# Loading interpolation weights of a deformable convolution in several two-column pieces, in a four-layer convolution kernel

## The chip, the cores and the metric

The kernel runs on one core of one Trainium2 chip. The metric is the device time of one execution in microseconds (us), lower is better.

## The reference

The input is `x` of shape (32, 256, 14, 14) in float32. Four residual blocks follow each other, each of the form `x = x + block(groupnorm(x))` with 32 groups:

- L0: a bottleneck of three convolutions (1x1, 3x3, 1x1) whose weights are mixed for each sample from 8 experts by a sigmoid router.
- L1: an input projection, a depthwise convolution over the 196 tokens, a gather of the tokens in a permuted order, a selective scan (2 heads, 8 states), the gather back, gating and an output projection.
- L2: a deformable 3x3 convolution between two 1x1 convolutions with batch norms.
- L3: a bottleneck whose three convolutions are squared.

The change lies in L2. Its core, cut to what matters (`off` comes from a 3x3 convolution of the same activations):

```python
py = hh + ky + dy                 # row of each tap k at each pixel, float
px = ww + kx + dx
v00, v01, v10, v11 = gather(floor and floor+1 of py and px)   # 0 outside the image
val = v00*wy0*wx0 + v01*wy0*wx1 + v10*wy1*wx0 + v11*wy1*wx1
out = einsum('bckhw,ock->bohw', val, w)
```

Bilinear interpolation is a product of two hat functions: the weight of image pixel (u, v) for tap k and output pixel n is relu(1 - |py - u|) * relu(1 - |px - v|). The kernel uses that form, so no pixel is gathered there.

## The kernel before

The 32 samples go in 16 groups of G = 2. All constants and weights stay in SBUF. Each of the thirteen stages of a group (`STAGES`) is cut into steps, and each engine runs its steps of all groups in an order that is fixed when the kernel is built: `planned` sorts them by the due times in `PLAN` plus an offset for each group (`FROM`), so the stages of neighbouring groups lie beside each other on every engine. Every engine works through its list in order and waits for semaphores as it comes to them. Each Landed semaphore pair alternates between even and odd groups.

The deformable convolution is done so in one group (stages `f2`, `d2`):

1. TensorE spreads the offsets to 126 rows (9 taps times 14 positions) of 196 pixels, once for y and once for x. ScalarE turns them in place into hats: `c_hat[b]`, 126 x 2 x 196, for each sample b (L1125, L1130).
2. SyncE stores the x hats to `hat_dram[g % 2][b]`, 9 taps x (14 columns v x 196 pixels n) (L1796).
3. TensorE applies the tap weights to the activations before the interpolation; the result `c_z` goes out to `z_dram` (L1804, two stores of 1764 rows of 256 bytes) and comes back turned as `c_zt` with 126 rows (L1815).
4. SyncE loads the x hats back into `c_w[b]`, 126 x 14 x 196: the source is a tap's row, repeated for the 14 positions of y (a dimension of step 0). `load_hats` (L607 to L618) is called four times in a group: first columns 0 to 5 of both samples (h = 0: 126 rows of 4704 bytes), then, after the load of `c_zt`, columns 6 to 13 (h = 1: 126 rows of 6272 bytes), one sample after the other. `VSPLIT` holds the two ranges.
5. VectorE multiplies each of the four pieces with the y hats as soon as that piece has landed (L1586 to L1588, recorded as L1301).
6. TensorE sums over the 126 rows: 14 columns x 2 samples, in seven parts (L909 to L922). The first part waits for the h = 0 pieces and `c_zt`, the fourth for all four multiplies.

On VectorE the order around the multiplies is: the last layer's two steps of the group before (`d_o`, `x`), the copy `a_w`, the four multiplies `c_w`, the small steps of the group norm (`gm` to `a_am`), `a_m`, and then the gating `b_gate` of the next group's scan. On SyncE the order is: stores of the hats and of `c_z`, `load_hats` for (b0, h0) and (b1, h0), the load of `c_zt`, `load_hats` for (b0, h1); some 12 us later the two stores of `b_yt` to `y_turned` (the scan's result, L1786), `load_hats` for (b1, h1), the two stores of the output (L1821), and later the loads of the next stages. GpSimd's four indirect DMAs (L1263) wait for both stores of `b_yt` and gather its rows into `b_yp`; TensorE turns `b_yp` (L859), VectorE multiplies with the gate, GpSimd adds `b_res` (L1215), and the output projection `outw` follows on TensorE.

Of the kernel before, what the change touches and what calls it, by code (L numbers as in the profile page):

```python
# [13 lines left out]
BATCH, CH, HW = 32, 256, 14  # L14
N = HW * HW
G = 2
# [6 lines left out]
TAPS = 9  # L23
# [15 lines left out]
VSPLIT = (slice(0, 6), slice(6, HW))  # L39
# [306 lines left out]
def first(g):  # L346

    return g == 0
# [4 lines left out]
def build(nc, a, out, at98, at128, at_scan):  # L353
    ctx = ExitStack()
    with ctx:
        def sb(name, shape, kind=F32):
            return ctx.enter_context(nc.sbuf_tensor(name, shape, kind))
# [4 lines left out]
        def sem(name):  # L362
            return ctx.enter_context(nc.semaphore(name))
# [131 lines left out]
        c_w = [sb(f"c_w{b}", [TV, HW, N]) for b in range(G)]  # L495
# [18 lines left out]
        hat_dram = [nc.dram_tensor(f"hat_turned{j}", (G, TAPS, HW * N), F32).ap() for j in range(2)]  # L514
# [10 lines left out]
        def sig(name, per=1):  # L525
            return Signal(sem(name), per)
# [3 lines left out]
        def landed(name, per=16):  # L530
            return Landed([sem(f"{name}_{j}") for j in range(2)], per)
# [54 lines left out]
        z_out = [landed(f"z_out{m}") for m in range(2)]  # L586
        z_in = landed("z_in")
        hat_out = [landed(f"hat_out{b}") for b in range(G)]
        hat_in = [[landed(f"hat_in{b}_{h}") for h in range(2)] for b in range(G)]
        c_w_ok = sig("c_w", 2 * G)  # L590
        c_xb = sig("x_and_bias_c")

# [8 lines left out]
        def filled(eng, f, g, ring=R):  # L601
            eng.wait_ge(ring.filled(f, g), ring.full(f, g))
# [4 lines left out]
        def load_hats(sp, b, h, g):  # L607

            if h == 0:
                if b == 0 and g:  # L610
                    filled(sp, "acc", g - 1, H)
                if first(g):
                    sp.wait_ge(ranked, 1)
                sp.wait_ge(*hat_out[b].at(g))
            lo, hi = VSPLIT[h].start * N, VSPLIT[h].stop * N
            sp.dma_start(c_w[b][:, VSPLIT[h], :].rearrange("p v n -> p (v n)"),
                          hat_dram[g % 2][b][:, lo:hi].unsqueeze(1).to_broadcast([TAPS, HW, hi - lo]))\
                .then_inc(hat_in[b][h].sem(g), 16)  # L618

        block = ctx.enter_context(nc.Block())  # L620

# [1142 lines left out]
        def _(sp):  # L1764
# [42 lines left out]
            def d2(i, part, g):  # L1807
                if i == 0:
                    load_hats(sp, part, 0, g)
                if i == 2:  # L1810
                    load_hats(sp, part, 1, g)
                if i == 1:
                    for m in range(2):
                        sp.wait_ge(*z_out[m].at(g))
                    sp.dma_start(c_zt[:, :, :].rearrange("p b (v o) -> p b v o", o=MID),  # L1815
                                 z_dram[g % 2].rearrange("b t (y v) o -> (t y) b v o", v=HW)).then_inc(z_in.sem(g), 16)
# [115 lines left out]
```

## Time and profile before

| | us |
|---|---|
| median of 3 runs | 1047.15 |
| lowest and highest of them | 1043.2, 1052.07 |
| the profiled execution | 1048.19 |
| its span, first to last instruction | 1046.0 |
| TensorE busy in it | 935.8 |
| VectorE busy in it | 731.9 |

The profiled execution is 1.04 us above the median, and 2.2 us of it lie outside the span. Rows of the trace name a line of the kernel, an engine, an operation and `out<-in` by the program's names. L1301, L1309 and L625 are lines of helpers, so many operations share them. Engine names with a q (SPq) are the engine's sequencer, which issues DMAs. The mean granted clock of TensorE over the span is 0.971 of full speed.

### The profile page before, as it was taken

Reading aid. Unit: us, or ns where it says so; the run is one execution under the profiler, and the core shown is the slowest. Engines: PE = TensorE matmul, PEld = TensorE weight load, DVE = VectorE, ACT = ScalarE, POOL = GpSimd, SP = SyncE. Lnnn points to the kernel's source line nnn. Section 1 sums busy time; section 2 is a strip of 40 time slices with the busy share of each in tenths; the row PEclk is TensorE's granted clock in tenths of the full one; section 3 lists DMA queues with packets and bytes.
Section 4 is the critical chain, followed back from the end, with each engine's and each line's share of the span. In section 5 each row is a group of like instructions: output and inputs, shape, how many; then the busy total and the mean of one; then the engine's idle time right before and its main releaser. Section 6 shows DMA issues by size and latency. Waiting matters only on the chain.

```text
span 1046.0 us, 19785 instructions
## 1 busy us (share of the span) xinstructions
PE 935.8 (89%) x7460; PEld 635.9 (61%) x7460; DVE 731.9 (70%) x2047; ACT 550.1 (53%) x1155; POOL 362.4 (35%) x320
## 2 busy tenths in 40 slices
PE   3788988999999899999999999999999998887766
PEld 2555656666666566666666666666666665646454
DVE  2567377786878587878878687878787868756332
ACT  1143353756556474748475655657474747361412
POOL 3013433435251625344342525152524343342200
PEclk9889999999999999999999999999999999889998
DMA  9101153352626253544536262626353444426060
GB/s 220 37 8 44 40 141 121 85 177 75 184 75 178 70 169 108 145 128 116 161 94 188 76 190 72 182 79 168 96 164 113 128 130 118 147 64 189 15 207 16
DMA packets 116547, 123.33 MB, mean 118 GB/s; under 512 B 64802, under 2 KB 99750, under 8 KB 116454
## 3 DMA queue, kind: packets, MB, share of 16 engines
q1 hardware_dynamic: 107812, 105.45, 34.6%
q0 software_dynamic: 6144, 13.71, 4.6%
q10 hardware_dynamic: 2498, 2.91, 1.2%
q8 instruction: 60, 0.98, 0.4%
q14 instruction: 33, 0.27, 0.1%
HBM read 84.31 MB, written 37.73 MB: 117 GB/s over the span
## 4 chain that ended last, share of the span: by engine, by line
PE 30%; DVE 24%; issue 17%; POOL 13%; ACT 9%; DMA 5%; SPq 1%; ACTq 0%; POOLq 0%; DVEq 0%
PE ps L625 27%; DVE c_w L1301 4%; ACT y L986 3%; POOL rs L1215 3%; POOL b_ex L1215 3%; POOL b_cr L1215 2%; POOL b_yp L1263 2%; ACT L986 2%; POOL b_res L1215 2%; DVE y L1306 2%; DVE x L1309 2%; DVE st L1336 2%; DMA b_yp<-y_turned,b_to 2%; DVE b_xf L1309 1%; DVE y L1309 1%
## 5 line engine op out<-in xcount | busy, mean ns | idle before, releaser
L1263 POOL DMA_INDIRECT b_yp<-y_turned,b_to x64 | 90.3, 1411 | 271.5 <-DMA y_turned<-b_yt 256.9
L625 PE MATMUL ps<-y,inw 128*128 128x392 f32 x384 | 140.2, 509 | 1.3 <-DVE y L1306 1.3
L1215 POOL TENSOR_TENSOR rs<-ve,root 128x4 f32<-128x4 f32 x64 | 66.1, 1032 | 200.9 <-DVE ve L1305 200.4
L1336 DVE BATCH_NORM_STATS2 st<-x 128x6 f32<-128x196 f32 x256 | 73.7, 350 | 88.0 <-POOL x L1215 76.0
L1301 DVE TENSOR_TENSOR c_w<-c_w,c_hat 126x1176 f32<-126x1176 f32 (+1 forms) x64 | 97.8, 1580 | 11.2 <-DMA c_w<-hat_turned 11.2
L625 PE MATMUL ps<-c_w,c_zt 126*64 126x196 f32 x896 | 88.7, 345 | 11.6 <-DVE c_w L1301 6.9
L625 PEld LDWEIGHTS ps<-y,inw 128*128 128x128 f32 x384 | 70.6, 194 | 46.4 <-issue 6.8
L625 PE MATMUL ps<-w,a_S 128*32 128x384 f32 (+2 forms) x1280 | 81.6, 392 | 7.5 <-DVE a_S L1309 5.7
L625 PE MATMUL ps<-c 128*128 128x256 f32 (+1 forms) x284 | 86.7, 442 | 0.0
L986 ACT ACT_TABLE_LOAD x50 | 64.2, 1283 | 37.5 <-PE ps L625 36.7
L625 PEld LDWEIGHTS ps<-c_w,c_zt 126*64 126x64 f32 x896 | 63.8, 142 | 31.8 <-issue 14.3
L1237 POOL DMA_INDIRECT x_turned<-b_xt,b_to x64 | 63.2, 987 | 35.2 <-DVE b_xt L1312 20.4
L986 ACT ACTIVATE y<-x,gs,rs 128x196 f32<-128x196 f32 x128 | 60.0, 539 | 17.0 <-DVE gs L1309 15.5
L625 PEld LDWEIGHTS ps<-c 128*128 128x128 f32 x284 | 50.9, 192 | 20.2 <-issue 11.6
L625 PEld LDWEIGHTS ps<-w,a_S 128*32 128x32 f32 x1280 | 36.8, 112 | 36.7 <-issue 27.9
L1215 POOL TENSOR_TENSOR b_ex<-s_half,b_ab 98x8 f32<-98x8 f32 x16 | 36.7, 2297 | 63.4 <-ACT b_ab L986 63.4
L625 PE MATMUL ps<-b_xp,b_cd 98*98 98x128 f32 x256 | 51.2, 281 | 4.3 <-DVE b_re L1301 4.3
L625 PE MATMUL ps<-b_res,outw 128*128 128x392 f32 x128 | 50.7, 543 | 4.0 <-POOL b_res L1215 3.9
L986 ACT ACTIVATE a_th<-ps,rb 128x2 f32<-128x2 f32 x96 | 19.8, 259 | 57.8 <-PE ps L625 57.8
L625 PE MATMUL ps<-b_us,b_re 128*98 128x128 f32 x256 | 50.0, 276 | 0.0
L986 ACT ACTIVATE b_us<-ps 128x512 f32<-128x512 f32 x16 | 9.6, 597 | 74.6 <-PE ps L625 74.6
L625 PE MATMUL ps<-c,b_md 98*128 98x196 f32 (+1 forms) x256 | 39.5, 306 | 9.2 <-DVE b_md L1301 9.2
(203 smaller groups left out, 2025.3 us busy)
## 6 DMA issues: line engine op xcount, KB each, us to landing
c_w<-hat_turned SPq DMA_DIRECT2D x32, 771.8 KB
c_w<-hat_turned SPq DMA_DIRECT2D x32, 578.8 KB
z_turned<-c_z SPq DMA_DIRECT2D x32, 441.0 KB
c_zt<-z_turned SPq DMA_DIRECT2D x16, 882.0 KB
b_xp<-x_turned SPq DMA_DIRECT2D x32, 222.0 KB
x<-in_x SPq DMA_DIRECT2D x32, 196.0 KB, 2.7
y_turned<-b_yt SPq DMA_DIRECT2D x32, 196.0 KB
out<-x SPq DMA_DIRECT2D x32, 196.0 KB, 7.3
```

The lines of the kernel that those rows point to most:

```text
L625: return nc.tensor.matmul(o, l, r, start=start, stop=stop)
L986: return nc.scalar.activation(o, i, f, **kw)
L1215: return nc.gpsimd.tensor_tensor(out=o, in0=x, in1=y, op=op)
L1237: nc.gpsimd.indirect_dma_start(out=x_dram[g % 2], out_offset=bass.IndirectOffsetOnAxis(ap=to[:, m, h:h + 1], axis=0), in_=XT[:, m, h].rear ...
L1263: nc.gpsimd.indirect_dma_start(out=YP[:, m, h].rearrange("p b d -> p (b d)"), out_offset=None, in_=y_dram[g % 2], in_offset=bass.IndirectO ...
L1301: return nc.vector.tensor_tensor(out=o, in0=x, in1=y, op=op)
L1306: return nc.vector.tensor_scalar(o, x, s1, s2, op0, op1)
L1309: return nc.vector.scalar_tensor_tensor(out=o, in0=x, scalar=s, in1=y, op0=op0, op1=op1)
L1336: last = nc.vector.bn_stats(st[s][:, 2 * c + b, :], x[:, c, b, :])
```

## The change

`load_hats` issues one DMA for every two columns instead of one for the whole range: three for h = 0 and four for h = 1, each with 126 rows of 1568 bytes. The loads of one range count on the same semaphore, whose count for a group grows to 48 or 64. The calls stand in the same places of SyncE's order, and nothing else changes: VectorE's multiplies still take the whole range at once and wait for all of its loads.

```diff
-        hat_in = [[landed(f"hat_in{b}_{h}") for h in range(2)] for b in range(G)]
+        hat_in = [[landed(f"hat_in{b}_{h}", 16 * (VSPLIT[h].stop - VSPLIT[h].start) // 2) for h in range(2)] for b in range(G)]
...
-            lo, hi = VSPLIT[h].start * N, VSPLIT[h].stop * N
-            sp.dma_start(c_w[b][:, VSPLIT[h], :].rearrange("p v n -> p (v n)"),
-                          hat_dram[g % 2][b][:, lo:hi].unsqueeze(1).to_broadcast([TAPS, HW, hi - lo]))\
-                .then_inc(hat_in[b][h].sem(g), 16)
+            for v in range(VSPLIT[h].start, VSPLIT[h].stop, 2):
+                sp.dma_start(c_w[b][:, v:v + 2, :].rearrange("p v n -> p (v n)"),
+                             hat_dram[g % 2][b][:, v * N:(v + 2) * N].unsqueeze(1).to_broadcast([TAPS, HW, 2 * N]))\
+                    .then_inc(hat_in[b][h].sem(g), 16)
```

## Rows read from the trace of the kernel before

**Rows 1.** The page: busy time, and the chain that ended last.

```profile
PE 935.8 (89%) x7460; PEld 635.9 (61%) x7460; DVE 731.9 (70%) x2047; ACT 550.1 (53%) x1155; POOL 362.4 (35%) x320
...
PE 30%; DVE 24%; issue 17%; POOL 13%; ACT 9%; DMA 5%; SPq 1%; ACTq 0%; POOLq 0%; DVEq 0%
```

**Rows 2.** Stage windows: span, busy and count by engine, TensorE clock, DMA share, GB/s.

```profile
284.60:340.50 55.90, 53.64 (x454) 36.34 (x453) 44.45 (x125) 34.16 (x73) 20.89 (x18) 1.00 0.45 131
340.50:400.40 59.90, 55.17 (x453) 37.34 (x452) 44.62 (x124) 34.11 (x73) 24.27 (x20) 0.97 0.42 124
...
679.70:736.20 56.50, 53.63 (x454) 36.42 (x453) 44.53 (x125) 34.17 (x73) 21.08 (x19) 1.00 0.47 131
```

**Rows 3.** The chain of waits around one group's multiplies, 555 to 582 us.

```profile
568.08 5.99 DVE c_w L1301 x4
...
575.06 0.57 DVE b_gate L1301
...
575.70 0.81 POOL b_res L1215
...
577.74 4.37 PE ps L625 x23
```

**Rows 4.** SyncE in order of time, 500 to 625 us, DMA issues only.

```profile
546.39 2.27 SPq L616 DMA_DIRECT2D c_w<-hat_turned  x2
549.94 0.32 SPq L1815 DMA_DIRECT2D c_zt<-z_turned  x1
550.32 0.78 SPq L616 DMA_DIRECT2D c_w<-hat_turned  x1
562.75 1.73 SPq L1786 DMA_DIRECT2D y_turned<-b_yt  x2
564.53 0.78 SPq L616 DMA_DIRECT2D c_w<-hat_turned  x1
565.35 0.99 SPq L1821 DMA_DIRECT2D out<-x  x2
589.38 0.80 SPq L1777 DMA_DIRECT2D b_xp<-x_turned  x2
```

**Rows 5.** DMA queues in three windows: 559 to 561, 538.5 to 539.5, 571.5 to 572.

```profile
DMA packets 76, 0.48 MB, mean 238 GB/s; under 512 B 0, under 2 KB 0, under 8 KB 76
...
q1 hardware_dynamic: 76, 0.48, 57.7%
...
q1 hardware_dynamic: 393, 0.29, 98.1%
...
q1 hardware_dynamic: 108, 0.08, 48.5%
```

**Rows 6.** VectorE in order of time, in four places.

```profile
570.58 3.49 DVE L1301 TENSOR_TENSOR c_w<-c_w,c_hat 126x1568 f32<-126x1568 f32 x2
...
740.93 1.79 DVE L1301 TENSOR_TENSOR c_w<-c_w,c_hat 126x1568 f32<-126x1568 f32 x1 [0.40 <-DMA c_w<-hat_turned]
...
172.75 1.79 DVE L1301 TENSOR_TENSOR c_w<-c_w,c_hat 126x1568 f32<-126x1568 f32 x1 [0.58 <-DMA c_w<-hat_turned]
...
1003.00 1.38 DVE L1301 TENSOR_TENSOR c_w<-c_w,c_hat 126x1176 f32<-126x1176 f32 x1 [0.68 <-DMA c_w<-hat_turned]
...
1012.66 1.79 DVE L1301 TENSOR_TENSOR c_w<-c_w,c_hat 126x1568 f32<-126x1568 f32 x1 [4.80 <-DMA c_w<-hat_turned]
1016.02 1.79 DVE L1301 TENSOR_TENSOR c_w<-c_w,c_hat 126x1568 f32<-126x1568 f32 x1 [1.57 <-DMA c_w<-hat_turned]
```

**Rows 7.** GpSimd's first gather in three groups, and TensorE's wait in one.

```profile
566.78 1.11 POOL L1263 DMA_INDIRECT b_yp<-y_turned,b_to  x1 [15.34 <-DMA y_turned<-b_yt]
...
736.00 1.08 POOL L1263 DMA_INDIRECT b_yp<-y_turned,b_to  x1 [16.39 <-DMA y_turned<-b_yt]
...
341.14 1.65 POOL L1263 DMA_INDIRECT b_yp<-y_turned,b_to  x1 [17.23 <-DMA y_turned<-b_yt]
...
350.49 0.53 PE L859 MATMUL ps<-c,b_yp 98*128 98x98 f32 x4 [1.91 <-DMA b_yp<-y_turned,b_to]
```

**Rows 8.** The tile `c_w`: SyncE's issues of its loads, min, median and max in ns.

```profile
L616 SPq DMA_DIRECT2D c_w<-hat_turned x64: 738/776/2099, 147.2 to 1001.0; - x64
```

## The prediction

> **What bounds the kernel now.** I began with the page. TensorE is busy 89% of the span, but the chain that ended last gives it only 30% and VectorE 24%, and only 5% to DMAs [rows 1]: the work is passed between engines, and small waits decide. Next I cut the span into periods, one group each, from the first multiply of `c_w` to that of the next group. Quiet periods take 55.9 us at full clock, one takes 56.5 and one 59.9 with the clock at 0.97 [rows 2]. So the cost of a late event can be read here: the difference of periods. The chain of waits then tells what sits on the path where the change acts: the four multiplies of `c_w`, without a gap, then VectorE's small steps, `b_gate`, GpSimd's `b_res` and the output projection [rows 3]. A multiply that starts late therefore moves everything behind it. SyncE itself is mostly idle: from 550.32 + 0.78 to 562.75 and from 566.34 to 589.38 it issues nothing [rows 4].
>
> **Issue time.** A load costs SyncE 0.78 us at the median [rows 8] and some 0.04 us to the next. Ten more in a group are 8.2 us of SyncE, in three places. (1) Before `c_zt`: 4 more, 3.3 us. The load of `c_zt` goes from 549.94 to about 552.0 (2.27 + 4 x 0.82 behind 546.39; it had waited some in between), its transfer waits behind the hats in any case, and TensorE first needs it after the multiplies that start at 568: nothing. (2) At 550.32: 3 more, over by 555.3, while the next issue is due at 562.75: nothing. (3) At 564.53: 3 more, 2.5 us. Behind them stand only the two output stores, which go from 565.35 to 567.8; nobody needs their buffers in this group, and SyncE's next step is due at 589.38 [rows 4]. What matters there is whether the fourth load is issued before the first three have drained: issues are 0.82 us apart, and a load's data takes longer than that (below), so the data sets the pace. Issue: nothing.
>
> **Data time.** Between 559 and 561 us only rows of 6272 bytes are under way: 76 packets take 57.7% of 16 engines for 2 us, 18.5 us, so 243 ns each, on 0.577 x 16 = 9 engines; 126 rows are 14 for each engine, 3.4 us a load. In the stretch of the input loads, 393 packets (784 bytes but for the small ones that count up the semaphores) take 98.1% of 16 engines for 1 us, 40 ns each [rows 5]. A line through the two gives 1568 bytes 69 ns, against 61 for a quarter of 6272. So an h = 1 load grows from 14 x 243 = 3.4 to 56 x 69 = 3.9 us, +0.5, and an h = 0 load by +0.35. Bounds: +0.3 (a small fixed part) and +0.75 (the same share where the transfer is slowed by others; the last load is, it lasts from about 566 to 571.5).
>
> Does every load pay a fixed latency besides? The tail shows two loads that queue together: the multiplies behind them begin 1016.02 - 1012.66 = 3.4 us apart, each having waited for its load [rows 6], which is the data time alone. Queued loads hide each other's latency. The Trainium skill, "DMA: Bandwidth & Descriptors", section "Anatomy of one DMA", gives about 2.0 us plus bytes at 436 GB/s for a DMA, and its "Rules for kernel authors" advise to coalesce. By an estimate from that page four loads one after the other would take 9.8 us in place of 3.8, and the sum would rise by some 70 us; the 3.4 us between the tail's landings speak against it.
>
> **Term 1, the last load (b1, h1), in every period.** Its packets are gone at 571.5: from there on the queue's packets average 0.08 MB / 108, the output stores' size [rows 5]. In the period that had to wait, the multiply started about 0.5 us after its last packet, an estimate by the same reading at 740.4 and 740.93 [rows 6]. So in a quiet period the load lands at about 572.0, and the multiply starts at 570.58 + 1.78 = 572.3 to 572.4 [rows 6]: 0.35 us in hand. +0.5 leaves +0.15 us in each of some 12 periods: 1.8 us. Bounds: 0 and 0.4 x 12 = 5.
>
> **Term 2, head and tail.** The first group's last multiply already waits 0.58 us for its load: +0.5. In the last group nothing covers the loads: the multiplies wait at 1003.00, 1012.66 and 1016.02 [rows 6], and all four loads and `c_zt` stand in one queue. +0.35 x 2 + 0.5 x 2 = 1.7, of which I take 1.6. Together 2.1 us; bounds 1.0 and 3.5.
>
> **Term 3, the store of `b_yt`.** It stands in the same queue behind (b0, h1), and what hangs on it has a threshold. In quiet periods the first gather starts at 566.78, 1.2 us before the first multiply at 568.0; at 736.00, 0.2 us before, the period is 0.6 us longer; at 341.14, 0.7 us after the multiply at 340.5, the gather takes 1.65 in place of 1.11 us, TensorE waits 1.91 us for `b_yp`, and the period is 4.0 us longer [rows 2, 7]. So a store that lands 0.7 us later costs next to nothing, and one that is 1.5 us late costs 4. The change pushes the end of (b0, h1) back by 2 x 0.35 + 0.5 = 1.2 us. In a quiet period that load's end (its issue at 550.32, behind the first two and `c_zt`) leaves some 1.4 us before the store's packets, and the first of the two stores has slack to the second, issued 1.4 us later: free. In the period that ends at 736.20 the queue was already late, and 1.2 more crosses the threshold: 59.9 - 56.5 = 3.4 us. I take one crossing, 3.4; bounds 0 and three of them, 11, since runs of the same kernel spread over 1043.2 to 1052.07, as two periods more or less with such a hit would do.
>
> **Sum.** 1.8 + 2.1 + 3.4 = 7.3 us on 1048.19 gives 1055.5. The profiled execution stands 1.04 above the median of the runs shown, so for a median 1054.4; I say 1054.
>
> **Rivals.**
> *The pace is set by SyncE's issue.* For: issues of these loads took up to 2.1 us [rows 8] and 1.1 each while the queue was full of `c_z` [rows 4]. Against: at 564.53 the queue is nearly empty, and the load there took 0.78. At 2.1 us each the fourth would be issued 6.3 us after 564.53 and land some 3.4 us on, at 574.2, 1.9 us late: x 13 = 25, so 1073. It decides from 1.5 us each on.
> *Each small packet pays the slowdown of the busy stretch.* The last load lasts 5.4 us (566.1 to 571.5), 385 ns a packet in place of 243. If those 140 ns are a price for each packet and not for its bytes, 56 packets cost 11.7 us, 6 us late in 13 periods: 1048 + 78 = 1126. For: I can't see what slows them. Against: it has no sign in the quiet stretches.
> *Faster: finer packets let other traffic through.* The stores of `b_yt`, the gathers and fetches of instructions share engines with rows of 6272 bytes; between small rows they wait less. If this takes away two of the hits of 4 us (the period 340.50 to 400.40 is one) and the terms above are at their low bounds, it is 1047 - 8 + 1 = 1040. Against: the gather's time is not what is late in quiet periods, so nothing is won there.
> *No change at all*, when the line through the two packet sizes overstates the small ones: the slack of 0.35 us takes it, the tail adds 1: 1048, inside the first case's range.
>
> **How the numbers follow.** Forecast with 0 to 3 crossings, 1047 to 1062: 0.70. No change: 0.06. Issue pace: 0.07. Packet price: 0.05. Faster: 0.12. Ends: the faster case at 1042, and the forecast's upper end with a little of the issue rival, 1064. One per cent of 1047 is 10.5 us, about what a measurement of this kernel tells from no change. Faster by more than that is a part of the faster case, 0.06; slower are both bad rivals and the forecast with three crossings, 0.26; between, 0.68.
>
> **What would show it.** Right: quiet periods of 55.9 to 56.3 us; the fourth multiply waiting 0.1 to 0.2 us for `c_w`; issues of 0.78 us; the last two multiplies of the tail 3.9 us apart instead of 3.4; one more period near 59.9 with the first gather behind the first multiply. Wrong: if the hats' loads issue faster or slower than 0.78, if they use other than 9 engines, if rows of 1568 bytes take far from 69 ns, or if periods fall below 55.8, which would mean that the loads or the gather bounded them where I saw VectorE.

## The result and the profile after

| | before | after |
|---|---|---|
| median of 20 runs, us | 1043.95 | 1048.84 |
| lowest, us | 1033.08 | 1043.31 |
| the profiled execution, us | 1048.19 | 1048.32 |
| its span, us | 1046.0 | 1046.1 |

The ratio of after to before is 1.0067, with a 95% interval from 1.0038 to 1.0096: slower by 7.0 us of 1043.95 (4 to 10). All ratios here leave out executions more than 1.5% above the fastest of their kernel, which before the change are six of 20 (the fastest is 1033.08, the slowest 1060.0) and after it one (3854.84 us). The size of the loss hangs on that: the medians are 4.9 us apart, and with only the 3854.84 left out the means are 1045.5 and 1048.9, 3.4 us apart, plus or minus 3.6 by the scatter of both. So the kernel is slower by some 3 to 7 us, less than one per cent, and the sign rests on the ratio and on the steps of the trace together. The two profiled executions take the same time, so the difference must not be read from their totals. It is read from the steps.

The page of the kernel after, first part, DMA count and queue of SyncE:

```profile
PE 937.3 (90%) x7460; PEld 639.4 (61%) x7460; DVE 731.3 (70%) x2047; ACT 550.0 (53%) x1155; POOL 361.7 (35%) x320
...
DMA packets 138149, 123.35 MB, mean 118 GB/s; under 512 B 66242, under 2 KB 129414, under 8 KB 138054
...
q1 hardware_dynamic: 129412, 105.46, 34.6%
```

The engines do the same work [rows 1]. Before, the page had 116547 packets, 123.33 MB and the same 34.6% for SyncE's queue, so the bytes and the share of the DMA engines stay too, in more packets. What moved is when things land. SyncE in order of time, after the change:

```profile
546.76 5.39 SPq L616 DMA_DIRECT2D c_w<-hat_turned  x6
552.26 0.43 SPq L1815 DMA_DIRECT2D c_zt<-z_turned  x1
552.74 3.15 SPq L616 DMA_DIRECT2D c_w<-hat_turned  x4
563.12 1.73 SPq L1786 DMA_DIRECT2D y_turned<-b_yt  x2
564.90 3.13 SPq L616 DMA_DIRECT2D c_w<-hat_turned  x4
568.07 0.98 SPq L1821 DMA_DIRECT2D out<-x  x2
```

Against [rows 4] (this period starts 0.4 us later), `c_zt` is issued 2.0 us later, SyncE is done with (b0, h1) 7 us before its next step, and the output stores are issued 2.3 us later. Now the periods, cut at the first multiplies again (span, then busy time and count of each engine, TensorE's clock, DMA share, GB/s):

```profile
231.20:287.00 55.80, 53.62 (x453) 36.45 (x452) 44.32 (x124) 34.06 (x73) 22.04 (x19) 1.00 0.43 126
287.00:343.50 56.50, 53.65 (x453) 36.35 (x452) 44.48 (x124) 34.16 (x73) 22.04 (x19) 1.00 0.46 129
...
399.50:456.10 56.60, 53.66 (x454) 36.34 (x453) 44.49 (x125) 34.17 (x73) 22.06 (x19) 1.00 0.44 130
456.10:512.10 56.00, 53.60 (x453) 36.35 (x452) 44.47 (x125) 34.11 (x73) 22.03 (x19) 1.00 0.45 131
...
680.30:736.90 56.60, 53.61 (x454) 36.33 (x453) 44.59 (x125) 34.16 (x73) 22.04 (x19) 1.00 0.46 131
...
sum 561.70, PE 536.28 PEld 363.72 DVE 444.62 ACT 341.33 POOL 220.28; mean PE 53.63 PEld 36.37 DVE 44.46 ACT 34.13 POOL 22.03
```

Ten periods take 561.7 us, 56.2 each, where a quiet one took 55.9 [rows 2]: +0.3. Against the mean of the nine others of the same stretch before, 56.0 without the long one, it is +0.2. The busy time of TensorE stays at 53.6 of them and its clock at 1.00. None is near the 59.9 us of the period 340.50 to 400.40 before. That period was 4 us of the profiled execution before, which is why the two totals agree. Without it the execution after is 4.1 us longer: 1.5 before the first multiply of the first group (169.25 against 167.80, with no wait for a load; the kernels of this document begin it anywhere from 164.5 to 177.0), 1.2 in the first period, 1.7 in the ten, 0.5 in the four behind them, and 0.8 less from the last group's first multiply to the end. VectorE's waits for the loads (total us, times, longest), first of before, then of after:

```profile
DVE c_w L1301 <- DMA c_w<-hat_turned: 11.2, 8, 4.8
```

```profile
DVE c_w L1301 <- DMA c_w<-hat_turned: 16.0, 12, 4.9
```

The fourth multiply in a period, in the head and in the tail, after:

```profile
291.95 1.79 DVE L1301 TENSOR_TENSOR c_w<-c_w,c_hat 126x1568 f32<-126x1568 f32 x1 [0.55 <-DMA c_w<-hat_turned]
...
798.00 1.79 DVE L1301 TENSOR_TENSOR c_w<-c_w,c_hat 126x1568 f32<-126x1568 f32 x1 [0.76 <-DMA c_w<-hat_turned]
...
175.66 1.79 DVE L1301 TENSOR_TENSOR c_w<-c_w,c_hat 126x1568 f32<-126x1568 f32 x1 [2.05 <-DMA c_w<-hat_turned]
...
1003.91 1.38 DVE L1301 TENSOR_TENSOR c_w<-c_w,c_hat 126x1176 f32<-126x1176 f32 x1 [0.55 <-DMA c_w<-hat_turned]
...
1014.06 1.79 DVE L1301 TENSOR_TENSOR c_w<-c_w,c_hat 126x1568 f32<-126x1568 f32 x1 [4.92 <-DMA c_w<-hat_turned]
1017.53 1.79 DVE L1301 TENSOR_TENSOR c_w<-c_w,c_hat 126x1568 f32<-126x1568 f32 x1 [1.68 <-DMA c_w<-hat_turned]
```

The wait in the period that starts at 287.0 is 0.55 us and the period is 0.6 longer: a short wait costs its own length. In the head the wait grew from 0.58 to 2.05 us, in the tail the two last multiplies stand 3.47 us apart instead of 3.36, and the last one 13.6 us behind the first of its group instead of 13.0 [rows 6]. The landing itself can be read from the packets of the hats: in the ten periods the last packet of (b1, h1) ends 3.9 us behind the first multiply in the mean, where it ended 3.4 us behind it before. GpSimd's first gather is where it was, 1.25 us ahead of the first multiply (568.37 and 736.88), also where it came late before [rows 7]:

```profile
567.12 1.15 POOL L1263 DMA_INDIRECT b_yp<-y_turned,b_to  x1 [15.31 <-DMA y_turned<-b_yt]
...
735.64 1.15 POOL L1263 DMA_INDIRECT b_yp<-y_turned,b_to  x1 [15.31 <-DMA y_turned<-b_yt]
```

### The profile page after: what moved, and what is told of

Same layout as the page of the kernel before. It is cut to its first block, busy times and chain, and to the rows that moved or that the text cites. A ratio compares the mean times of both kernels' runs of the same rounds, so it can differ in the third digit from the quotient of the medians.

```text
span 1046.1 us, 19945 instructions
## 1 busy us (share of the span) xinstructions
PE 937.3 (90%) x7460; PEld 639.4 (61%) x7460; DVE 731.3 (70%) x2047; ACT 550.0 (53%) x1155; POOL 361.7 (35%) x320
## 3 DMA queue, kind: packets, MB, share of 16 engines
q1 hardware_dynamic: 129412, 105.46, 34.6%
## 4 chain that ended last, share of the span: by engine, by line
PE 30%; DVE 21%; issue 16%; POOL 11%; ACT 10%; DMA 8%; SPq 4%; ACTq 0%; POOLq 0%; DVEq 0%
PE ps L625 28%; DMA c_w<-hat_turned 5%; ACT y L986 3%; POOL rs L1215 3%; DVE c_w L1301 3%; POOL b_ex L1215 2%; POOL b_res L1215 2%; POOL b_cr L1215 2%; DVE st L1336 2%; ACT L986 2%; SPq L616 2%; DVE y L1306 2%; SPq L1825 1%; DVE y L1309 1%; ACT b_xc L986 1%
## 5 line engine op out<-in xcount | busy, mean ns | idle before, releaser
L625 PE MATMUL ps<-c,b_md 98*128 98x196 f32 (+1 forms) x256 | 41.6, 317 | 8.4 <-DVE b_md L1301 8.4
```

The lines of the kernel that those rows point to most:

```text
L625: return nc.tensor.matmul(o, l, r, start=start, stop=stop)
```

## The experiments

Two theories stood against each other. **L**: the cost is the late landing of the last load (b1, h1), for which the fourth multiply waits. **Q**: the cost comes from the three earlier ranges, which push `c_zt` and the store of `b_yt` back in the queue. Each ratio is to runs of the kernel before on the same chip: `last_only` to `two_early`, `fourteen` and `fourteen_after` on one, the others on a second. The kernel after was not timed again beside them. `PIECES[b][h]` lists the column ranges that `load_hats` issues one after the other. Line numbers shift a little from kernel to kernel.

**last_only**

```diff
+PIECES = ((((0, 6),), ((6, 14),)), (((0, 6),), ((6, 8), (8, 10), (10, 12), (12, 14))))
```

> Only the last load of a group (b1, h1) is cut into four, the other three stay whole. Theory L (the cost comes from the landing of the last load, which the fourth multiply waits for): the fourth multiply starts later than 4.29 us behind the first in most of the periods 1 to 12, by 0.3 us on average as after the change, and the kernel is 3 to 5 us slower than before. Rival Q (the cost comes from the three earlier pieces, which push c_zt and the store of b_yt back in the queue): the fourth multiply starts at 4.29, and the time is that of before within 2 us.

Measured: 1046.99 us median against 1044.02, ratio 1.0006 (0.9967 to 1.0044).

```profile
DVE c_w L1302 <- DMA c_w<-hat_turned: 16.8, 11, 4.9
```

The waits are those of after, 16.8 us in 11 times, but the time shows no loss beyond its interval, which reaches to 4.6 us. The trace speaks for L, the time for nothing. It also shows what the periods of after do not: a last load can land so late that it makes a long period by itself. Here the multiply waits 2.16 us, the period takes 59.3 us with the clock at 0.97, and the first gather is in time, 1.24 us ahead of 676.80:

```profile
676.80:736.10 59.30, 55.10 (x454) 37.32 (x453) 44.50 (x125) 34.19 (x73) 22.03 (x19) 0.97 0.44 125
```

```profile
683.32 1.79 DVE L1302 TENSOR_TENSOR c_w<-c_w,c_hat 126x1568 f32<-126x1568 f32 x1 [2.16 <-DMA c_w<-hat_turned]
```

```profile
675.56 1.14 POOL L1264 DMA_INDIRECT b_yp<-y_turned,b_to  x1 [15.32 <-DMA y_turned<-b_yt]
```

The period that starts at 394.9 takes 58.1 us behind a wait of 0.94 us in the same way.

**all_but_last**

```diff
+PIECES = ((((0, 2), (2, 4), (4, 6)), ((6, 8), (8, 10), (10, 12), (12, 14))), (((0, 2), (2, 4), (4, 6)), ((6, 14),)))
```

> The first three ranges are cut, (b1, h1) stays one load. Theory L: the fourth multiply starts at 4.29 us behind the first in quiet periods, periods of 55.9 us, the time within 2 us of before (the tail alone costs 0.5 to 1). Rival Q: nearly the whole cost of the change, 5 to 7 us, with the store of b_yt landing later or a period more near 59.9.

Measured: 1045.04 against 1044.02, ratio 1.0028 (0.9991 to 1.0064). The four multiplies of one period, its length, and the waits of the whole execution:

```profile
508.83 6.07 DVE L1302 TENSOR_TENSOR c_w<-c_w,c_hat 126x1176 f32<-126x1176 f32 x4
```

```profile
508.80:564.70 55.90, 53.66 (x454) 36.39 (x453) 44.45 (x125) 34.17 (x73) 22.03 (x19) 1.00 0.45 132
```

```profile
DVE c_w L1302 <- DMA c_w<-hat_turned: 11.6, 6, 5.2
```

Ten added loads less three, 7 in a group, and the periods are the quiet ones of before: 3.3 us more of SyncE ahead of `c_zt` and the pushed queue are free, as far as the trace shows. The interval of the time allows anything from nothing to 6.7 us, so these two runs alone don't decide.

**halves**

```diff
+PIECES = ((((0, 6),), ((6, 10), (10, 14))), (((0, 6),), ((6, 10), (10, 14))))
```

> Both h = 1 ranges as two loads of four columns (rows of 3136 bytes), h = 0 whole. If the price goes by the row's size (a line through 40 ns for 784 bytes and 243 for 6272), a load of h = 1 takes 14 x 2 x 127 ns = 3.6 us against 3.4 whole and 3.9 in two-column pieces: it lands 0.15 us later, inside the slack of 0.35, the fourth multiply waits in few periods, and the time is within 2 us of before. If each added load costs a fixed time of its own, it is a third of the change's cost or more: the multiply waits 0.1 us a period or more, 2 us.

Measured: 1046.0 against 1044.02, ratio 1.0024 (0.9991 to 1.0057). Waits 12.3 us in 8 times, against 11.2 in 8 before, with periods such as

```profile
563.70:619.60 55.90, 53.63 (x454) 36.33 (x453) 44.43 (x125) 34.15 (x73) 21.97 (x20) 1.00 0.45 132
```

One added load with rows of 3136 bytes fits into the slack, as far as the trace shows; the interval of the time reaches to 6.0 us. That speaks against a fixed price of a queued load.

**two_early**

```diff
-            for v in range(VSPLIT[h].start, VSPLIT[h].stop, 2):
+            cols = list(range(VSPLIT[h].start, VSPLIT[h].stop, 2))
+            if h == 1:
+                cols = [(b, v) for v in (cols + [] if b == 0 else cols[EARLY:])]
+                if b == 0:
+                    cols += [(1, v) for v in range(VSPLIT[1].start, VSPLIT[1].start + 2 * EARLY, 2)]
...
```

With `EARLY = 2` the columns 6 to 9 of (b1, h1) are issued behind (b0, h1), and 10 to 13 stay in the old place.

> The kernel after, but two of the four loads of (b1, h1) are issued right behind (b0, h1), before the stores of b_yt. Same rows, same number of loads. Theory L: the last two pieces are in before the fourth multiply, which starts at 4.29 in quiet periods; but the two early ones stand ahead of the store of b_yt (1.9 us more in a queue that has 0.6 us of room after the change), so in several periods the first gather comes late, and each that begins behind the first multiply costs 3.5 to 4 us: between 0 and 20 us slower than before. Rival Q without a threshold: as after the change, 5 to 7 us, in proportion to the delay.

Measured: 1058.1 median against 1044.02 (1045.57 to 1073.48), 14 us slower; ratio 1.0107 (1.0068 to 1.0146), without its three longest executions, one of which, 1068.69 us, is the profiled one. The fourth multiply no longer waits, and the first gather comes late in some periods. A period whose gather starts 0.35 us ahead of the first multiply, one with a late gather, and both gathers:

```profile
280.60:336.50 55.90, 53.66 (x454) 36.41 (x453) 44.44 (x125) 34.16 (x73) 20.79 (x19) 1.00 0.44 132
336.50:398.00 61.50, 56.75 (x453) 38.41 (x452) 44.61 (x124) 34.08 (x73) 24.23 (x20) 0.94 0.40 119
```

```profile
336.46 6.07 DVE L1309 TENSOR_TENSOR c_w<-c_w,c_hat 126x1176 f32<-126x1176 f32 x4
```

```profile
280.25 1.08 POOL L1271 DMA_INDIRECT b_yp<-y_turned,b_to  x1 [16.20 <-DMA y_turned<-b_yt]
...
337.15 1.63 POOL L1271 DMA_INDIRECT b_yp<-y_turned,b_to  x1 [17.25 <-DMA y_turned<-b_yt]
339.09 2.60 POOL L1271 DMA_INDIRECT b_yp<-y_turned,b_to  x1 [0.30 <-issue]
```

The threshold of term 3 is real: the gather that starts 0.7 us behind the first multiply makes its period 5.6 us longer, more than the 3.5 to 4 expected, and the one 0.35 us ahead costs nothing. So the store of `b_yt` is what must not be pushed, and the change as made doesn't push it far enough.

**after_reordered and before_reordered**

```diff
-        (267792, 268119, 268119, 268265, 277531, 279459),
+        (267792, 268119, 268119, 269875, 277531, 279459),
```

> The kernel after, with one change of VectorE's order: the fourth multiply stands behind the small steps of the group norm and a_m (1.0 us of work), ahead of b_gate. The last load lands as late as after the change. Theory L: in 1.0 us more the load has always landed, so the multiply doesn't wait, quiet periods are 55.9 us, and 3 to 4 us of the change's cost are back: near the time of before, 0.996 to 1.003 of it. Rival Q (queue and store of b_yt) or R (some cost spread over the kernel): the time stays at 1.005 or more, since nothing of the queue is changed.

> The kernel before with the same new place of the fourth multiply. In it the multiply rarely waits, so there is little to win by it: 0.5 us in the few periods where it did, and a_m with what follows runs 1.8 us earlier. 0.995 to 1.002 of before. If the new order itself costs something (TensorE's sum needs the fourth multiply 1.0 us later), it shows here as periods above 55.9.

Measured: after_reordered 1043.98 against 1048.27, ratio 0.9983 (0.9940 to 1.0027); before_reordered 1044.1, ratio 0.9981 (0.9947 to 1.0016). The fourth multiply in a period of after_reordered, without a wait in front, two periods, and one of before_reordered:

```profile
339.95 1.79 DVE L1301 TENSOR_TENSOR c_w<-c_w,c_hat 126x1568 f32<-126x1568 f32 x1
```

```profile
334.50:390.50 56.00, 53.63 (x454) 36.42 (x453) 44.50 (x125) 34.19 (x73) 21.95 (x20) 1.00 0.46 133
390.50:446.60 56.10, 53.58 (x453) 36.38 (x452) 44.58 (x125) 34.14 (x73) 22.04 (x19) 1.00 0.46 130
```

```profile
402.80:458.80 56.00, 53.63 (x454) 36.36 (x453) 44.53 (x125) 34.19 (x73) 22.02 (x19) 1.00 0.45 131
```

The waits of after_reordered for the loads:

```profile
DVE c_w L1301 <- DMA c_w<-hat_turned: 11.6, 6, 5.9
```

This is the strongest evidence for L. All loads of the change are there, in the same places and sizes, and the last one lands as late (its last packet ends 3.9 us behind the first multiply in the mean, as after the change); only the multiply starts 5.45 us behind the first instead of 4.29, and in none of the first thirteen groups does it wait. With the new order in both, the kernels with and without the change are level, in time and in the length of the periods. The interval of the ratio lies below that of the kernel after (1.0038 to 1.0096), but that one comes from other runs and may be high, as said above. Q doesn't fit: nothing of the queue was touched. The new order itself costs 0.1 us a period (56.0) and wins nothing measurable for the kernel before.

**one_last**

```diff
+PIECES = ((((0, 6),), ((6, 14),)), (((0, 6),), ((6, 7), (7, 8), (8, 9), (9, 10), (10, 11), (11, 12), (12, 13), (13, 14))))
```

> Only (b1, h1) is cut, into eight loads of one column (rows of 784 bytes). Row size: 112 x 40 ns = 4.5 us against 3.4, so 1.1 us longer, 0.75 beyond the slack. Issue: eight at 0.79 are 5.5 us to the last one's issue, which then is 2.0 us behind the first multiply, its data 1.5 us later, in at 4.6 or so, the multiply at about 5.1 in place of 4.29. Theory L: +0.7 to 1.2 us a period, 13 periods, 9 to 15 us slower than before (1.009 to 1.014), the periods at 56.6 to 57.1. Rival (the lateness is hidden by other work): the periods stay near 56.

Measured: 1071.16 against 1048.27, ratio 1.0227 (1.0177 to 1.0278), 23 to 24 us where 9 to 15 were expected. The waits for the loads sum to 30.9 us in 19 times, less than 20 more than before, so some 4 us came on top. Three periods, behind waits of 0.68, 1.41 and 1.00 us of the fourth multiply:

```profile
464.70:521.40 56.70, 53.67 (x453) 36.40 (x452) 44.57 (x125) 34.19 (x73) 22.02 (x19) 1.00 0.45 130
578.20:635.80 57.60, 53.74 (x454) 36.50 (x453) 44.65 (x125) 34.20 (x73) 22.07 (x19) 1.00 0.44 128
289.70:347.80 58.10, 55.03 (x453) 37.31 (x452) 44.48 (x125) 34.13 (x73) 21.24 (x19) 0.97 0.43 127
```

The last one has TensorE busy 1.4 us more for the same work, at a lower clock, though its wait is shorter than that of the second. This run takes row size and number of issues together and doesn't tell them apart.

**issue_late**

```diff
+            if (b, h) == (1, 1):
+                for k in range(3):
+                    sp.dma_start(late[:, k, :],
+                                 hat_dram[g % 2][b][:, 0:4].unsqueeze(1).to_broadcast([TAPS, HW, 4])).then_inc(late_in.sem(g), 16)
...
```

This is the kernel before with three loads of 16 bytes a row ahead of the last one.

> The kernel before, whole loads, but three loads of 16 bytes a row stand ahead of (b1, h1) in SyncE's order, each issued in 0.78 us: the big one is issued 2.35 us later. Its rows are whole. Data that starts 2.35 us later lands 2.35 us later, less the slack of 0.35: the fourth multiply at 6.2 us, 1.9 to 2.0 late in each period. If a late multiply costs its lateness, periods of 57.8 to 57.9 and 25 us slower (1.024); if idle time lets TensorE's clock fall as well, more, up to 40 us.

Measured: 1107.26 against 1048.27, ratio 1.060 (1.0542 to 1.0659), more than the upper end. One multiply, the matmul that had to wait with it, its period and the next, and the stretch behind the multiply:

```profile
422.16 1.79 DVE L1308 TENSOR_TENSOR c_w<-c_w,c_hat 126x1568 f32<-126x1568 f32 x1 [2.10 <-DMA c_w<-hat_turned]
```

```profile
424.09 0.56 PE L866 MATMUL ps<-c,b_yp 98*128 98x98 f32 x4 [2.27 <-DVE gm L1352]
```

```profile
415.70:476.50 60.80, 56.64 (x453) 38.28 (x452) 44.48 (x124) 34.08 (x73) 22.03 (x19) 0.94 0.42 121
476.50:535.70 59.20, 55.07 (x453) 37.20 (x452) 44.52 (x124) 34.15 (x73) 22.02 (x19) 0.97 0.44 125
...
422.00:430.00 8.00, 5.91 (x34) 4.59 (x35) 4.50 (x12) 0.72 (x3) 2.96 (x3) 0.72 0.15 50
```

The multiply is 2.1 us late and the period 4.9 us longer; behind the same wait (2.08 us) the next period is only 3.3 us longer, at a clock of 0.97. TensorE stood idle for 2.27 us, and its granted clock was 0.72 over 422 to 430. The level of 1.2 GHz is half of 2.4, so a mean of 0.72 is more than half of these 8 us at the low one. TensorE's busy time grew by 3 us over the period (56.64 against 53.6).

**fourteen and fourteen_after**

```diff
-        ("expand", expand),
+        ("expand", expand.transpose(0, 1, 3, 2)),
...
-                          hat_dram[g % 2][b][:, lo:hi].unsqueeze(1).to_broadcast([TAPS, HW, hi - lo]))\
+                          hat_dram[g % 2][b][:, lo:hi].unsqueeze(0).to_broadcast([HW, TAPS, hi - lo]))\
...
+                    for b in range(G):
+                        sp.dma_start(c_zt[:, b, :],
+                                     z_dram[g % 2][b].rearrange("t (y v) o -> y t (v o)", v=HW)).then_inc(z_in.sem(g), 16)
```

The 126 rows now stand in the order (y, tap), `c_zt` is loaded by one DMA for each sample, and the hats' store turns its rows in the same way.

> The kernel before, whole loads, with the 126 rows in the order (y, tap) instead of (tap, y), so the repeated source has 14 as its outer size and not 9 (the load of c_zt becomes two). If the outer sizes of both sides decide how many engines a load gets, the hats run on 14 engines instead of 9: a load of h = 1 takes 9 x 243 ns = 2.2 us instead of 3.4. Theory L: the fourth multiply never waits, in the tail the four loads take 4 us less, the head a little less, 3 to 8 us faster than before (0.993 to 0.997). Rival: still 9 engines, or the same bytes limited elsewhere: landing as before, time as before.

> The same order of rows with the change's two-column loads. On 14 engines a load of 1568-byte rows takes 9 x 69 = 0.6 us, less than the 0.78 that its issue takes: the four loads of (b1, h1) land when the last is issued, 1.08 us ahead of the first multiply, plus 1.5 and 0.6, so near 1.6 us behind it, 2 us ahead of need. The fourth multiply doesn't wait, the change's cost is gone: within 0.3% of fourteen, and faster than before.

Measured: fourteen 1039.54 against 1044.66, ratio 0.9967 (0.9936 to 0.9997), the one kernel here whose whole interval is below 1, if barely, and one of ten that were tried; which of its edits wins is not told apart. fourteen_after 1044.42, ratio 0.9995 (0.9961 to 1.0030), is level with before, so the change's cost isn't visible there; that it would be faster than before, as expected, is not shown. In the profiled execution of fourteen (1054.46 us), the queue from 282 to 283 us, and the tail:

```profile
DMA packets 35, 0.21 MB, mean 213 GB/s; under 512 B 1, under 2 KB 1, under 8 KB 35
...
q1 hardware_dynamic: 35, 0.21, 89.9%
```

```profile
1019.88 1.79 DVE L1302 TENSOR_TENSOR c_w<-c_w,c_hat 126x1568 f32<-126x1568 f32 x1 [4.61 <-DMA c_w<-hat_turned]
1022.57 1.79 DVE L1302 TENSOR_TENSOR c_w<-c_w,c_hat 126x1568 f32<-126x1568 f32 x1 [0.90 <-DMA c_w<-hat_turned]
```

All but one of these packets are rows of hats. Their share is 0.90 of 16 engines, 14.4 of them, against 9 in [rows 5]. But the rate is 213 GB/s, less than the 238 of the nine: more engines, each slower, with some 420 ns for a row of 6272 bytes (0.899 x 16 us over 34 rows) instead of 243. In the tail a load takes 2.7 us, not the 2.2 expected from the engines alone and not the 3.4 of before.

## Why the prediction came out right, and where it didn't

The forecast was +7.3 us; the ratio gives 7.0, the medians 4.9, the means 3.4. The time that it stated, 1054 us, is 5 above the measured 1048.84, since the three runs that it started from had their median 3.2 us above that of the twenty. The main place was right: the wait of the fourth multiply, which all_but_last and after_reordered take away and last_only keeps. The sum was not made of what it said: nearly half of it was a crossing that did not come, and that the total lies so near the ratio's 7.0 is luck.

- **Issue: nothing.** Right. The loads are issued at 0.78 us distance, the last at 567.3 or so, and neither SyncE's delay ahead of `c_zt` nor that of the output stores shows as a wait.
- **Data time, 69 ns.** Right. In a stretch of (b0, h1) after the change 268 packets take 58.5% of 16 engines for 2 us, 70 ns each:

```profile
q1 hardware_dynamic: 268, 0.42, 58.5%
```

- **Term 1, 0.15 us in 12 periods, 1.8 us.** Too small: +0.2 to +0.3 a period, by which periods before it is set against, so 2 to 3 us in the ten above. The growth of the load itself was well sized: its last packet ends 0.5 us later in the mean. The error was to subtract a slack of 0.35 from a fixed growth of 0.5. The landing scatters (waits from 0 to 0.8 us), an early landing gives nothing back, and the mean of the waits is more than the wait at the mean. The term also had no place for a landing that is late enough to lower the clock, as the 59.3 us of last_only show with the same last load.
- **Term 2, 2.1 us.** Head +1.5 in place of +0.5; in the tail the first multiply waits 0.1 us less and the last one is 0.6 further behind it, so +0.5 in place of 1.6 (0.1 of it between the last two loads, in place of 0.5). The sum is near, its parts are not, and the end came 0.8 us sooner behind that first multiply than before, so nothing of the tail's part reaches the total of this execution. In the head other transfers share the engines; that its wait is the change's own in full isn't shown by one execution.
- **Term 3, one crossing, 3.4 us.** This step failed. No period near 59.9 is in the profiled execution after, and the first gather starts as early as before. (b0, h1) is later, but the gap before the store of `b_yt` absorbs it. That there is a threshold was rightly read, as two_early shows with 5.6 us; the chance of a crossing was not. The reading was also off by one period: the gather at 736.00 opens the period from 736.20, as the one at 341.14 opens the 59.9 us from 340.50, and that period takes 56.3, of which 0.40 is the multiply's wait [rows 6]:

```profile
736.20:792.50 56.30, 53.58 (x453) 36.30 (x452) 44.44 (x124) 34.09 (x73) 21.74 (x20) 1.00 0.45 131
```

  The 0.6 us of the period that ends at 736.20 do not come from a late gather: its own starts 1.2 us ahead. Whether the threshold is crossed more often over many runs than before stays open. The trace accounts for some 4 us; what lies between that and the ratio's 7 is within the interval.
- **Rivals.** Issue as the pace: not met at 0.78 a load; in one_last it may play a part. A price for each packet: excluded by periods of 56.2 and not 62, and by a last packet 0.5 us later and not 6. Faster, since finer packets let the stores of `b_yt` through: the first gather starts no earlier than before. No change at all: against it stand the ratio and the steps of the trace. The fixed latency of the Trainium skill ("DMA: Bandwidth & Descriptors", section "Anatomy of one DMA"), a fit to DMAs that GpSimd issues: these are SyncE's, the queued loads' data followed each other, and halves shows no trace of it.

## What to carry to other kernels

Before cutting a transfer, read two things: which instruction waits for its last byte, and by how much the landing varies there. Where the slack is as small as the scatter, count the mean of the late cases. Here the multiply waited for the whole range, so four landings could bring nothing; whether pieces pay where a consumer takes them one by one was not tried. Moving 1.2 us of ready work ahead of the waiting instruction took the cost of the change away, as far as these runs can tell.

## What the runs showed of the hardware that was not expected

- A lateness can cost its length or more than double. With the clock at 1.00, 0.55 us of wait made 0.6 of period. In issue_late 2.1 us became 3.3 or 4.9; in the period with 4.9 TensorE idled for 2.27 us, and its granted clock was 0.72 over 8 us. The length of the wait alone doesn't decide: in one_last a wait of 1.41 us left the clock at 1.00, and one of 1.00 us went with 0.97.
- The outer size of a repeated source sets how many engines a load gets: with 9 taps outermost 0.577 x 16 = 9, with 14 positions outermost some 14. The Trainium skill, "DMA: Bandwidth & Descriptors", section "Why a DMA increments its semaphore by 16 and not by 1", says that the largest number up to 16 which divides the outer size of both sides is taken; 9 for 126 and 9, 14 for 126 and 14: by that rule, the traces agree. That 14 engines moved no more than nine with hats alone in the queue (213 against 238 GB/s), and only 1.25 times as much in the tail (3.36 against 2.69 us), was not expected, and its cause wasn't looked for.
- GpSimd's indirect DMAs take longer when they begin in the first microseconds of the multiplies: 1.15 us ahead of them, 1.63 and 2.60 behind the first (two_early). It isn't every gather beside them: before the change, of two that begin 0.2 and 2.5 us behind the first multiply, the later one is short. Why was not tested.

```profile
568.20 2.02 POOL L1263 DMA_INDIRECT b_yp<-y_turned,b_to  x1 [0.30 <-issue]
570.52 0.98 POOL L1263 DMA_INDIRECT b_yp<-y_turned,b_to  x1 [0.30 <-issue]
```
